# Adjacency loads issued behind the K transposes of the next step, and row-broadcast pieces spread over three v pieces

## The edit

In batches 0 to 6, the load of an adjacency block, which stood at the end of step s and waited for the weights `wr` of block s+2, now stands in step s+1 just behind the transposes of that step, with the same wait; it is the same set of loads. The second and third row-broadcast pieces move: pieces 0, 1 stood behind v 5, piece 2 behind v 6, piece 3 behind v 7; now piece 0 stands behind v 5, piece 1 behind v 6, pieces 2 and 3 behind v 7. All engines follow the same order.

```diff
-    ROWS_AT = {5: (0, 1), 6: (2,), 7: (3,)}
+    ROWS_AT = {5: (0,), 6: (1,), 7: (2, 3)}
...
                     if s < T:
                         transposes(s)
+                    if not last and 0 < s < T - 1:
+                        load_adj(b, s + 3)
                     if s >= lag and not last:
                         store(b, s - lag)
                     if not last and s + 3 < T:
...
                             transpose_planes(m, s + 3)
                     if s >= lag:
                         next_xr(s - lag)
-                    if not last and s + 2 * AB < T + AB:
-                        load_adj(b, s + 2 * AB)
```

## What the kernel has to compute

```python
h = relu(layernorm(x))                         # x: 8 x 1024 x 512
z_l, z_g, v = h @ W_lang.T, h @ W_grav.T, h @ W_V.T
zn  = z_l / max(norm(z_l), EPS)
A_l = max(zn @ zn.T, 0) * not_eye
A_g = exp(-max(sq + sq.T - 2 * z_g @ z_g.T, 0) / (2 * sigma**2)) * not_eye
K_l = A_l * adj / max(sum(A_l * adj), EPS)     # sums over a row
K_g = A_g * adj / max(sum(A_g * adj), EPS)     # adj: 1024 x 1024, the same for all 8
K   = w_l * K_l + (1 - w_l) * K_g
out = x + (K @ v) @ W_O.T
```

## The kernel as it stood

| | |
|---|---|
| median of 3 runs | 1293.45 us (1291.27 to 1295.79) |
| profiled execution, its own time | 1290.94 us |
| its span in the trace | 1289.2 us |
| PE busy | 1254.0 us (97%) |
| DVE busy | 830.5 us (64%) |
| ACT busy | 543.9 us (42%) |
| POOL busy | 283.7 us (22%) |
| mean DMA rate | 127 GB/s |
| granted PE clock, mean | 0.996 |

### Profiler output for the unedited kernel

The page is one execution under the profiler, slowest core; times in us unless marked ns, Lnnn a source line. Parts: engine busy times, 40 slices in busy tenths (PEclk is TensorE's granted clock), DMA queues, the critical chain, the costliest instruction groups (busy, mean ns, idle before and its releaser), DMA issues.

```text
span 1289.2 us, 20019 instructions
## 1 busy us (share of the span) xinstructions
PE 1254.0 (97%) x7603; PEld 664.1 (52%) x7603; DVE 830.5 (64%) x2050; ACT 543.9 (42%) x801; POOL 283.7 (22%) x591
## 2 busy tenths in 40 slices
PE   7999999999999999999999999999999999999998
PEld 4465543655446554465545554464544655446644
DVE  5456785467755777457764668636776367753685
ACT  4335444244533445353552535515355254542231
POOL 4113240122402323032230413203121131400000
PEclk9999999999999999999999999999999999999999
DMA  6015388254973449543695427854388344980157
GB/s 245 1 34 103 90 189 183 90 107 91 203 166 97 88 93 218 150 116 78 123 216 149 92 63 160 185 146 102 70 175 187 106 102 93 194 187 31 49 105 189
DMA packets 337088, 163.34 MB, mean 127 GB/s; under 512 B 302176, under 2 KB 302176, under 8 KB 336992
## 3 DMA queue, kind: packets, MB, share of 16 engines
q1 hardware_dynamic: 336992, 162.06, 55.1%
HBM read 71.30 MB, written 16.78 MB: 68 GB/s over the span
## 4 chain that ended last, share of the span: by engine, by line
PE 46%; DVE 26%; ACT 13%; issue 8%; DMA 3%; POOL 3%; SPq 1%; POOLq 0%; ACTq 0%; DVEq 0%
PE bank L1015 36%; PE bank L1159 8%; ACT mask_g L717 4%; ACT mask_l L717 4%; DVE mask_g L853 3%; DVE zT L754 3%; DVE mask_g L864 2%; DVE mask_l L853 2%; DMA KT<-kn 2%; DVE rows L883 2%; DVE kn L883 2%; DVE mask_l L864 2%; DVE v L754 2%; ACT KT L593 1%; DVE deg L871 1%
## 5 line engine op out<-in xcount | busy, mean ns | idle before, releaser
L1015 PE MATMUL bank<-zT 128*128 128x128 f16 (+3 forms) x3456 | 380.1, 272 | 0.0
L1015 PE MATMUL bank<-hT,W 128*128 128x512 f16 x1536 | 341.1, 379 | 0.0
L1015 PEld LDWEIGHTS bank<-zT 128*128 128x128 f16 x3456 | 258.5, 98 | 121.5
L1159 PE MATMUL bank<-v,KT 128*128 128x512 f16 x1152 | 261.2, 384 | 14.2 <-DMA KT<-kn 14.1
L1015 PEld LDWEIGHTS bank<-hT,W 128*128 128x128 f16 x1536 | 150.0, 98 | 179.5 <-issue 0.6
L560 POOL COPY plane<-tri 128x256 uint16<-128x256 uint16 (+3 forms) x182 | 145.6, 833 | 264.5 <-DMA planeT<-plane 176.3
L1159 PEld LDWEIGHTS bank<-v,KT 128*128 128x128 f16 x1152 | 113.3, 99 | 155.1 <-issue 15.8
L1015 PE MATMUL bank<-W,hT 128*128 128x512 f16 x768 | 170.4, 379 | 4.4 <-ACT rows L667 4.4
L722 ACT ACTIVATE mask_l<-mask_l,wr 128x1024 f32<-128x1024 f32 x64 | 73.5, 1148 | 233.4 <-DVE wr L873 233.4
L754 DVE TENSOR_TENSOR zT<-bank,zT 128x512 f16<-128x512 f32 x128 | 87.4, 688 | 97.2 <-ACT zT L588 97.0
L921 DVE SCALAR_TENSOR_TENSOR tri<-bank,col,rows 128x512 f32<-128x512 f32 (+3 forms) x160 | 92.9, 588 | 70.0 <-PE bank L1015 69.8
(11 more groups left out here) (109 smaller groups left out, 1050.5 us busy)
## 6 DMA issues: line engine op xcount, KB each, us to landing
adjm<-in_adj_dram SPq DMA_DIRECT2D x64, 512.0 KB, 3.9
xr<-in_x_dram SPq DMA_DIRECT2D x64, 256.0 KB, 2.9
out_dram<-xr SPq DMA_DIRECT2D x64, 256.0 KB, 2.6
KT<-in_x_dram SPq DMA_DIRECT2D x56, 256.0 KB, 3.2
v<-in_x_dram SPq DMA_DIRECT2D x4, 512.0 KB, 11.7
planeT<-plane SPq DMA_TRANSPOSE x98, 3.8
tri<-in_L_gnn_W_O_dram SPq DMA_DIRECT2D x1, 1024.0 KB, 5.6
tri<-in_L_gnn_W_V_dram SPq DMA_DIRECT2D x1, 1024.0 KB, 8.2
```

Of the source, the lines that this page charges most:

```text
L1015: last = nc.tensor.matmul(dst, lhs(pl), rhs(pr), start=at == 0, stop=at == n - 1)
L1159: last = nc.tensor.matmul(product_bank(i, last_batch)[:, :], KT_of[i % KN][:, pl, j, :], v[:, pr, j, :], start=at == 0, stop=at == T * len ...
```

## On the chip

The kernel now needs 1.6% less time.

The changed kernel takes 1272.23 us (median of 6 runs, 1271.44 to 1274.56) against 1293.89 us before (6 runs, 1291.09 to 1295.79). The ratio is 0.984, with a 95% interval of 0.9825 to 0.9854: 21.7 us less. The profiled execution took 1271.54 us, its span is 1269.8 us, 19.4 us under the 1289.2 us of before.

The account below looks back on a forecast made before the run. The prediction took PE, busy 97% of the span, as the bound. It summed 1293.45 - 14.1 (transposes' wait) - 5 (clock) - 3 (row pieces) = 1271.4 and said 1272.5 us for possible remainders, range 1267 to 1284.

Parts of the forecast that it names:

- the transposes' wait: PE's wait for the K transposes at the product of row block 6: all 14.1 us in 7 waits gone.
- the clock: The 24 matmuls behind the wait, 7.03 instead of 5.34 us in three of seven batches: full clock, 5 us gained.
- the row pieces: v 7's wait for ACT's copy of row piece 0, 4.4 us in 7 waits: 3 us gained net.
- The step that failed: K transposes of block 6: both halves land at least 2.5 us sooner, more than the 2.01 us PE waited.
- no new wait: Transposes of block 7: stores and x loads ahead move earlier, the transposes with them, so no new wait there.
- The way to the other side: K transposes no sooner, adjacency load late for its mask, VectorE's chain slips about 1 us a batch: 1300 us; slower: 0.02.

## Looking back

### Why the prediction was right, and where it was not

**The time.** 1272.5 us was predicted, 1272.2 measured, in the range of 1267 to 1284. The sum has three terms, all near: the transposes' wait, the clock, the row pieces.

**The main cause.** PE no longer waits for the K transposes of block 6 ahead of its product with v. Before, it waited there 14.1 us in seven waits; after, 0.2 us (PE's waits over the whole span have 1.0 us in two waits, one of them in the last batch, which isn't touched). With the loads moved alone the kernel takes 1276.8 us, 16.7 of the 21.7 us. What held the transposes was a 512 KB adjacency load that SyncE kept back until the row weights were ready and then sent just ahead of them. It cost in three ways: the first transpose was issued 2.5 us after the split (DVE's making of the low half) had ended, where it now goes out 2.2 us before that end; the second was issued 1.3 us behind the first, 3.8 us after the split instead of 0.1; and PE started 5.7 us after the first issue, where it was 4.6 us with only 64 KB ahead. So the low half landed 8.0 us after the split before and 3.2 us after it in the changed kernel. Two other remedies gave the gain too: with the wait kept ahead of the transposes but the load behind them, 1270.6 us (there DVE's chain also ran 1.0 us a batch earlier, without which about 0.6 us of wait a batch would be left); with a third buffer that lets the load go early but leaves it ahead, 1274.0 us. How the old wait divides between SyncE's wait and the bytes of the load is not shown, since DVE's chain moved in the runs that take away one of them alone. The page "DMA: Bandwidth & Descriptors" of the Trainium skill says, in its section "Two DMAs through the same engine are not ordered", that within one queue of one DMA engine descriptors start in order. The traces are in line with it: all of this traffic is in one queue, and the 512 KB load took 1.1 us from the transposes where it stood ahead of them, and nothing where it stood right behind (PE started 4.6 us after the issue, as with 64 KB ahead).

**The step that failed: PE's need was taken as standing still.** The prediction set the 2.5 us of earlier issue against the 2.01 us that PE waited, as if DVE's chain kept its place against PE. It doesn't. From the split of block 0 to that of block 6 it is 61.8 us before and 63.8 us after, so PE comes free sooner after the split, 4.0 us instead of 6.1 in the mean. The wait is the delay of the issue, plus the time from issue to PE's start, less that time: before, 2.49 + 5.67 - 6.14 = 2.0 us a batch, as the trace has it. Landings only 2.5 us sooner would have left 2.0 + 2.2 - 2.5 = 1.7 us of it, as PE wanted them 2.2 us sooner. It vanished because they came 4.9 us sooner: 3.7 by the earlier issue of the low half, 1.2 by a shorter landing. Where the load was cut to 64 KB and the late issue stayed, the sum is 2.49 + 4.58 - 4.33 = 2.7 us a batch, a longer wait than before, and the time 1297.7 us. That the term of 14.1 us came as 13.9 is luck in part: two errors stood against each other. The landings moved by nearly twice the 2.5 us that the prediction set for them as the least, and PE's need, which it left in place, moved too.

**Why the chain got longer.** DVE's instructions were stretched where POOL's copies of planes ran beside them: a split of 1.21 us took 1.65. In the eight traces no split without such a copy beside it took over 1.29 us. DVE's busy time rose from 830.5 to 842.3 us for the same work, and over the eight kernels measured it rises and falls with the chain, from 824.6 us and 60.8 us to 844.9 and 64.0. The page "SBUF — State Buffer" of the Trainium skill, section "Who interferes with whom", says that a VectorE instruction with two SBUF inputs and a GpSimd one that reads SBUF share one port pair, and whichever starts second waits. The trace is in line with it: the stretched split has two SBUF inputs and starts 0.47 us behind POOL's copies. No run moved POOL's copies alone, so this cause is read from traces, not isolated.

**A step that missed in the small: "no new wait" at block 7.** There is one, 4.0 us in six waits where there was none of that kind. The transposes of block 7 stand behind an x load that waits for a store to land. The prediction held that they would move earlier with the rest, and they did: they landed 4.8 us after their split instead of 6.2. But PE wanted them 4.4 us after it instead of 9.1.

**The clock, 5 us.** The prediction took the slow products as a cost of the wait ahead of them. PE's busy time fell by 5.6 us, and three products of 7.03 us became 5.34. The mechanism held: in the kernel before, with matmuls put into the gap, the mean granted clock rose from 0.992 to 0.997 up to 0.998 to 1.000. But that kernel took 1293.7 us, as before; in its trace a gap came back behind the added matmuls, and both together took 20.9 us where the gap alone had taken 14.1. In the trace before, the drops stood behind the three longest waits (3.01, 2.36 and 2.01 us), none behind 1.94 us or less. The length of the wait alone doesn't decide it: in other traces a product took 7.03 us behind a wait of 2.21 us, and 5.34 behind 2.41. What the drops cost shows between the row pieces alone and the same with the load cut to 64 KB: of the 11.5 us between their spans 8.7 are PE's busy time, with two slow products in the one and six in the other. So the clock term is a part of the gain in the changed kernel, and is not shown as something to be had without removing the wait.

**The row pieces, 3 us.** The prediction had the v piece behind the row pieces take a bank that is free by then. With the row pieces moved alone the kernel took 1288.9 us, 4.6 us less (interval 1.7 to 7.0); PE's waits for ACT's copies fell by 3.5 us in the changed kernel. The mechanism and the size held.

**The way to the other side,** a load too late for its mask, didn't come: among the waits of the changed kernel there is none of a mask for the load. The slip of DVE's chain that it named did come, twice as large as its 1 us a batch, by another cause, and the earlier issue paid for it.

### What to carry to other kernels

A DMA that waits for something late, standing in the queue just ahead of a DMA that the bottleneck needs, can cost both by its wait and by its bytes; put it behind, or give it a buffer so that it can leave early. When a wait is to be removed, measure three things in the trace: when the data is ready, how long the transfer takes with what lies ahead of it, and when the bottleneck will want it; the last moves too. A change of the DMA order can move the helpers that wait for DMAs; here VectorE's chain grew by 2.0 us a batch where more of GpSimd's copies ran beside it, as much as the wait that was removed.

### What was not expected of the hardware

- The same DVE instructions took 4.04 us with GpSimd's copies beside them and 2.66 us mostly without. Even a 128x2 instruction can be caught: L871 took 1.03 us instead of 0.17 in the kernel before, at block 2 of the third batch.
- Cutting seven eighths of a load that was in the way made the kernel slower, from 1288.9 to 1297.7 us (by the ratios to the kernel before beside each it is 7 us).
- A TensorE gap filled with idle matmuls kept the mean clock near full level (0.998 to 1.000), and the time didn't move.
